# Loading each 1 MB adjacency block as two transfers of 512 KB with a semaphore each

### Which function is being tuned?

```python
h = jnp.maximum(_layernorm(x, axis=-1), 0.0)
A_hat = A + jnp.eye(n)                       # A = adj
d_inv_sqrt = A_hat.sum(axis=1) ** (-0.5)
A_norm = d_inv_sqrt[:, None] * A_hat * d_inv_sqrt[None, :]
out = x + (A_norm @ h) @ W.T + b
```

### What does the change do?

Every block is loaded by two transfers, tiles 0 and 1 and then tiles 2 and 3, the second with a semaphore of its own for each slot. `second` counts the block loads that a slot has had. The products with the block stationary, the row sums and the digit split wait for the second semaphore only where they come to tile 2; the first row sum of a strip and the diagonal blocks wait for both at once. Row pieces (`rows_adj`) stay one transfer of 1 MB. The plan and its order of work stay as they are.

```diff
+    second = [sum(loads[m][0] == "block" and slot_of[m] == k for m in range(n + 1)) for n, k in enumerate(slot_of)]
...
+        rest_loaded = [sem(f"rest_loaded{k}") for k in range(len(slot_places))]
...
-                    sp.dma_start(slot_ap(slot), adj[i, j]).then_inc(block_loaded[slot], 16)
+                    sp.dma_start(slot_ap(slot)[:, 0:2], adj[i, j][:, 0:2]).then_inc(block_loaded[slot], 16)
+                    sp.dma_start(slot_ap(slot)[:, 2:4], adj[i, j][:, 2:4]).then_inc(rest_loaded[slot], 16)
...
                 dve.wait_ge(block_loaded[slot_of[n]], 16 * fill[n])
+                if s == j or n == sum_order[s][0]:
+                    dve.wait_ge(rest_loaded[slot_of[n]], 16 * second[n])
...
                     for h in range(2):
                         dve.wait_ge(sums_done, sum_place[n] - 2 + h)
+                        if h == 1:
+                            dve.wait_ge(rest_loaded[slot_of[n]], 16 * second[n])
                         nc.vector.tensor_tensor(acc_sb[:], acc_sb[:], halves[:, h], ALU.add).then_inc(sums_done, 1)
...
                 for a in range(TILES):
+                    if a == 2:
+                        pe.wait_ge(rest_loaded[slot_of[n]], 16 * second[n])
                     for c in range(TILES):
...
                 for h in range(2):
+                    if h == 1:
+                        act.wait_ge(rest_loaded[slot_of[n]], 16 * second[n])
                     if 2 * k + h >= HALVES:
```

### What does the profiler show before the change?

The page is one execution under the profiler, slowest core; times in us unless marked ns, Lnnn a source line. Parts: engine busy times, 40 slices in busy tenths (PEclk is TensorE's granted clock), DMA queues, the critical chain, the costliest instruction groups (busy, mean ns, idle before and its releaser), DMA issues.

```text
span 964.7 us, 15721 instructions
## 1 busy us (share of the span) xinstructions
PE 880.6 (91%) x6308; PEld 818.6 (85%) x6308; DVE 535.1 (55%) x559; ACT 556.5 (58%) x982; POOL 118.1 (12%) x173
## 2 busy tenths in 40 slices
PE   0277899899899999999999999999999999999997
PEld 0166899799899999999999998989988888888885
DVE  5262251051141434165333146999988888888885
ACT  2834423325424254628866557854488787787785
POOL 4010200010000101012222103312100000000000
PEclk9999999999999999999999999999999999999999
DMA  9999999999999999999999999899999999999910
GB/s 342 418 421 420 422 418 403 414 416 405 423 416 417 415 415 419 421 420 419 419 422 417 416 420 416 348 414 363 339 423 418 397 387 390 391 385 388 388 69 33
DMA packets 53799, 373.39 MB, mean 387 GB/s; under 512 B 6096, under 2 KB 6224, under 8 KB 9312
## 3 DMA queue, kind: packets, MB, share of 16 engines
q1 hardware_dynamic: 52416, 368.14, 93.8%
q0 software_dynamic: 1312, 4.26, 1.3%
HBM read 368.18 MB, written 4.19 MB: 386 GB/s over the span
## 4 chain that ended last, share of the span: by engine, by line
PE 68%; DMA 27%; ACT 3%; SPq 1%; issue 1%; DVE 0%; POOL 0%; ACTq 0%
PE main_ps L900 33%; DMA block_sb<-adj 14%; PE main_ps L929 11%; PE main_ps L937 11%; PE main_ps L931 10%; DMA guest_sb<-rows_adj 7%; DMA block_sb<-rows_adj 4%; DMA guest_sb<-adj 2%; ACT block_sb L1008 1%; ACT guest_sb L1008 1%; PE turn_ps L946 1%; PE z_ps L878 1%; PE main_ps L910 1%; SPq L732 1%; SPq L729 1%
## 5 line engine op out<-in xcount | busy, mean ns | idle before, releaser
L900 PE MATMUL main_ps<-z_sb,block_sb 128*128 128x129 f32 (+1 forms) x3712 | 432.7, 277 | 21.0 <-DMA block_sb<-adj 20.0
L900 PEld LDWEIGHTS main_ps<-z_sb,block_sb 128*128 128x128 f32 x3712 | 424.8, 193 | 25.5 <-DMA block_sb<-adj 25.1
L1008 ACT ACTIVATE block_sb<-block_sb 128x2048 f32<-128x2048 f32 (+3 forms) x101 | 146.2, 1449 | 186.3 <-DMA block_sb<-rows_adj 186.3
L806 DVE TENSOR_TENSOR low_sb<-block_sb,high_sb 128x1024 fp32r<-128x1024 f32 x174 | 206.0, 1228 | 24.8 <-ACT high_sb L1040 24.3
L778 DVE TENSOR_TENSOR total_sb<-total_sb,main_ps 128x516 f32<-128x516 f32 (+1 forms) x98 | 67.5, 689 | 242.2 <-PE main_ps L900 242.1
L1040 ACT ACTIVATE high_sb<-block_sb 128x1024 fp32r<-128x1024 f32 x174 | 173.9, 1050 | 47.2 <-issue 37.6
L929 PE MATMUL main_ps<-high_sb,zhi_sb 128*128 128x512 f32 x456 | 180.1, 395 | 0.0
L931 PE MATMUL main_ps<-high_sb,zlo_sb 128*128 128x512 f32 x456 | 178.0, 390 | 0.0
L937 PE MATMUL main_ps<-low_sb,zhi_sb 128*128 128x512 f32 x456 | 122.5, 390 | 0.0
L900 PE MATMUL main_ps<-z_sb,guest_sb 128*128 128x129 f32 (+1 forms) x832 | 100.7, 281 | 17.4 <-issue 11.0
L900 PEld LDWEIGHTS main_ps<-z_sb,guest_sb 128*128 128x128 f32 x832 | 98.1, 197 | 18.2 <-issue 11.3
(11 more groups left out here) (55 smaller groups left out, 452.6 us busy)
## 6 DMA issues: line engine op xcount, KB each, us to landing
block_sb<-adj SPq DMA_DIRECT2D x203, 1024.0 KB, 9.1
block_sb<-rows_adj SPq DMA_DIRECT2D x74, 1024.0 KB, 10.4
guest_sb<-adj SPq DMA_DIRECT2D x53, 1024.0 KB, 7.9
guest_sb<-rows_adj SPq DMA_DIRECT2D x17, 1024.0 KB, 9.2
x_sb<-x SPq DMA_DIRECT2D x16, 256.0 KB, 9.6
out<-y_sb POOLq DMA_DIRECT2D x16, 256.0 KB, 4.4
wT_sb<-wT SPq DMA_DIRECT2D x1, 64.0 KB, 2.4
bias_sb<-b POOLq DMA_DIRECT2D x1, 64.0 KB, 7.0
```

Source lines behind the costliest of these rows:

```text
L806: nc.vector.tensor_tensor(low_sb[slot_of[n]][:, 2 * h:2 * h + 2], slot_ap(slot_of[n])[:, 2 * h:2 * h + 2], high_sb[(2 * k + h) % HALVES][: ...
L900: mm = nc.tensor.matmul(stat_tile(pair, c, width), tile[:, a, c * P:(c + 1) * P], z_sb[:, j, a, 0:width], start=first and a == 0 and c % 2 ...
L1008: nc.scalar.activation(piece, piece, ACT.Copy, accum_out=pieces_sb[:, s % 2, a, which:which + 1]).then_inc(pieces_done, 1)
```

### How fast was the old version?

| what | value |
|---|---|
| time, median of 3 runs | 965.67 us |
| the profiled execution: its own time / its span | 966.45 us / 964.7 us |
| TensorE busy | 880.6 us (91%) |
| VectorE busy / ScalarE busy | 535.1 us / 556.5 us |
| loads moved by the SyncE's queue | 368.14 MB in 52416 packets |
| transfers of 1024 KB: blocks / row pieces | 256 (203 + 53) / 91 (74 + 17) |
| chain that ended last: TensorE / DMA | 68% / 27% |
| median from issue to landing, block_sb<-adj | 9.1 us |

### What did the forecast say?

Transfers were taken to bound the kernel to about 600 us, TensorE after; 7 us for smaller packets less 2 to 3 us from earlier starts gave +4 us, so 969.5 us, range 959 to 982.

### Did it help?

Run time went up by 1.1%.

The changed kernel takes 976.75 us (median of 4 runs, 975.41 to 976.9) against 965.36 us (4 runs) for the kernel before: ratio 1.0111, 95% interval 1.0096 to 1.0126, slower by about 11 us. The profiled execution took 975.41 us with a span of 973.4 us, 8.7 us more than the span before.

The account below looks back on a forecast made before the run.

Parts of the forecast that it names:

- the transfers bound the first 600 us and the TensorE the rest: Full DMA engines at 411 to 420 GB/s set the pace to about 600 us; afterwards TensorE does, and nothing is gained.
- earlier starts do not add up where transfers are full: Up to 1.25 us off each TensorE wait for a block, but later blocks come no sooner; only the last wait counts.
- the sum: The forecast's total at the end: 7 us of added packet cost less 2 to 3 us gained, +4 us.
- 1.25 us and 1 to 3 us: Gains: first half landing 1.25 us sooner at the last wait; perhaps 1 to 3 us from slots freed sooner.
- the price of the smaller packets: Second transfer per block with 4 KB packets: no row prices it; bounds nothing to 0.5 us, taken as 0.05 us a block.
- the 2% by which the rates of the windows differed: Spread of DMA rates, 411 to 420 GB/s, between 120 and 600 us; basis for 0.05 us a block.
- some 145 blocks: Blocks moved in the first 600 us, beside rows and x, out of 250 MB at about 417 GB/s; added cost 7 us.
- the upper bound taken from the output's queue: Output's queue, mean packet 3.2 KB: 0.305% of engine time per MB beside 0.255% on loads; 20% more, 0.5 us a block.
- The forecast's way to the other side: Smaller packets cost nothing and earlier starts fill half of TensorE's idle time before 600 us: 960 us; faster given 0.31.
- the TensorE's 10.4 us of gaps: TensorE idle time in three 120 us windows between 120 and 600 us, busy 113.86, 119.22 and 116.49 us.

### Why the kernel became slower, and why the forecast was too low

The main cause is the packets. A half block is 4 KB in each partition where a whole one is 8 KB, and with the packets of 4 KB alone, one transfer and one semaphore as before, the kernel took 975.03 us beside 966.13 us: 9 of the 11 us. With twice the transfers but packets of 8 KB it took 966.48 us. The gaps between the halves in DRAM added about 4 us (978.97 us with them, 975.28 us without, both with readers that wait for the whole block), and the early start likely gave 1 to 2 us of this back.

Point by point:

- That the transfers bound the first 600 us and the TensorE the rest was right. Between 120 and 600 us the DMA engines stayed full, and their rate fell from 416 to 410 GB/s; the last wait of the TensorE for a block ended at 602.0 us instead of 593.2 us, and the 371.4 us after it did not move. With only the 91 blocks split that are loaded again for their products, all issued after 661 us, the kernel took 965.13 us.
- That earlier starts do not add up where transfers are full was right, and their worth was of the size forecast, as far as it can be read: the sum took 2 to 3 us (its two parts, 1.25 us and 1 to 3 us, make 2.3 to 4.3 us), and 1.4 to 2.2 us were measured, within overlapping intervals. Making every reader wait for both halves lengthened the TensorE's waits for blocks from 27.1 to 34.8 us, but the end moved only by a fraction of that.
- The step that failed is the price of the smaller packets. The forecast took 0.05 us a block, from the 2% by which the rates of the windows differed, and on some 145 blocks 7 us. The number of blocks was sound: by the trace 140 had been issued 8 us before the last wait ended. The price was not: with every reader waiting for the whole block, so that nothing is won back, the change cost 12.8 us (978.97 less 966.13), about 9 us of packets and 4 us of gaps, or 0.09 us for each of these blocks. That is 6 of the 7 us by which the forecast fell short. The DMA engines' busy time tells the same in size, 0.093 us a block (95.4% of 973.4 us less 93.8% of 964.7 us, over 256 blocks), but this is an average: the 91 blocks split after 661 us added only 0.045 us each. The spread of the windows' rates was no measure of a packet, and the upper bound taken from the output's queue, 0.5 us a block, stood at five times what was measured.
- The forecast said "a second transfer for each block, with packets of 4 KB for 8 KB" and priced the two as one. They are two things: the transfer is free here, the packets cost about 9 us. And a third was put at nothing because it was not seen: each transfer now reads 4 KB and leaves out the next 4 KB, about 4 us.
- The forecast's way to the other side, packets that cost nothing and starts that fill half of the TensorE's 10.4 us of gaps, did not come about. Between 120 and 600 us these gaps were in fact 16.5 us (480 less 463.49; the 10.4 us leave out the window from 240 to 360 us), and they grew to 20.7 us (480 less 459.25). 9.2 ns for each packet added, on engines that were full already, outweighed the earlier starts.

The size of the early start's gain stays open, and so does what in the chip makes a packet or a gap in the reads cost time; the runs show what they cost, not how.

### What carries over to other kernels?

Where the DMA engines are full, look at the bytes in one packet, here the contiguous run in one partition, before the number of transfers: packets of 4 KB for 8 KB cost 9 us here, twice the transfers nothing. So cut a load so that its rows stay whole, for example by partitions (that run cost nothing, but its readers waited for both halves and it gained nothing either). If rows must be cut, lay the halves out one behind the other, which saves the gaps but not the packets (975.28 us beside 978.97 us, and 965.76 us uncut). Earlier starts on the data did not add up over the waits: 7.7 us less waiting went with 1 to 2 us at the end. So price them once, and the added packets for every load ahead of the last wait of such a stretch. Where a full compute engine set the pace, the same cut was free here and gave nothing.

### What did the runs show of the hardware?

- Two packets of 4 KB took 9.2 ns more engine time than the one packet of 8 KB that they replace: 18.9 us over 2048 packets added on each engine, an average over the span.
- Between 120 and 600 us the kernels whose blocks came in packets of 8 KB there moved 415 to 418 GB/s (three profiled executions), those with packets of 4 KB 408 to 411 GB/s (four).
- Twice the transfers with twice the semaphore packets cost nothing that can be measured in a full queue: 966.48 us beside 966.13 us, 415 GB/s beside 416.
- Reads of 4 KB at a pitch of 8 KB took 978.97 us where the same packets without gaps took 975.28 us; busy engine time was 930.1 us beside 923.0 us, 0.028 us for each block.
